# h moves to two PSUM banks, all low parts to GpSimd, the sums over dims to a VectorE tensor_reduce

### What does this kernel compute?

```python
e = stack([tbl_f[ids[:, f]] for f in range(39)], axis=1)     # 1024 x 39 x 16
h, outs = e, []
for i in range(3):                                           # three layers
    z = einsum('bfd,bgd->bfgd', e, h)
    cur = relu(einsum('bfgd,fgl->bld', z, W_i) + b_i)        # 128 maps
    if i != 2:
        h, direct = cur[:, :64], cur[:, 64:]
    else:
        direct = cur
    outs.append(direct)
zsum = concatenate(outs, axis=1).sum(-1)                     # the sums over dims
t = concatenate([zsum, dense_ctx], axis=1)                   # 1024 x 272
y = relu(relu(t @ W_top1 + b_top1) @ W_top2 + b_top2) @ W_top3
```

### Which lines change?

h1 and h2 no longer have SBUF tiles of their own: both layers share two PSUM banks, one straight and one turned, so that h of the next layer is written once the products of the last have read it. GpSimd makes all eight low parts of a chunk, with the gathers spread between them. Its folds are gone; VectorE sums over dims with one strided tensor_reduce per 128 x 512 tile, late in the next layer. The gathered rows have two buffers, and the top layers take their banks from the released ones. Which tiles are split stays the same.

```diff
-        emb = sb("emb", [P, GATHERS * D])
+        emb = [sb(f"emb{i}", [P, GATHERS * D]) for i in range(2)]
...
-        h1, h2 = sb("h1", [P, 2, CH]), sb("h2", [P, 2, CH])
         ps = [pb("ps_layer0"), pb("ps_layer1"), pb("ps_layer2")]
-        ps_m = [pb(f"ps_m{i}") for i in range(4)]
+        h = [pb("h_straight"), pb("h_turned")]
+        ps_m = [pb("ps_m"), ps[0], h[0], h[1]]
...
         @block.gpsimd
+            def split_lo(job, c, q):
+                wait_apart(pool, hi_made[PSPLIT], count(job, c))
+                nc.gpsimd.tensor_tensor(part(z_lo, job, c, q), z_of(job, c, q), part(z_hi, job, c, q).bitcast(F32),
+                                        ALU.subtract).then_inc(lo_made[PSPLIT], 1)
...
-                    sum_dims(0, sum01, r01, r01_made, r01_used, c)
-                    if not (last and q + 3 >= QS):
-                        gather(c + 3)
-                    sum_dims(1, sum2, r2, r2_made, r2_used, c)
+                    split_lo(lo1[0], c, q)
+                    if more:
+                        gather_rows(c + 3, q + 3)
+                    split_lo(lo1[1], c, q)
+                    split_lo(lo1[2], c, q)
+                    if more:
+                        gather(q + 3, 0, 3)
+                    if not end:
+                        split_lo(lo0[0], c, q)
+                    if more:
+                        gather(q + 3, 3, 6)
+                    split_lo(lo2[0], c, q)
+                    if more:
+                        gather(q + 3, 6, 8)
+                    split_lo(lo2[1], c, q)
+                    split_lo(lo2[2], c, q)
+                    if more:
+                        gather(q + 3, 8, GATHERS)
+                    split_lo(lo2[3], c, q)
...
         @block.scalar
+                    split_hi(splits2[1], c, q)
+                    if not end:
+                        act.wait_ge(z_made[half2.kind], count(half2, c))
+                        relu_h(0, jobs0[-1], c)
+                    for j in splits2[2:]:
                         split_hi(j, c, q)
                     if not end:
+                        act.wait_ge(z_made[jobs2[-1].kind], count(jobs2[-1], c))
+                        relu_h_turned(0)
                         for j in early:
                             split_hi(j, c + 1, q + 1)
                     relu2(c)
...
         @block.vector
-            def split_lo(job, c, q):
-                dve.wait_ge(hi_made, count(job, c))
-                k, rows = ring(job, c, q), job.parts
-                nc.vector.tensor_tensor(z_lo[k][0:rows, 0:job.n, :], z[SPLIT][k][0:rows, 0:job.n, :],
-                                        z_hi[k][0:rows, 0:job.n, :].bitcast(F32),
-                                        ALU.subtract).then_inc(lo_made, 1)
...
+            def sum_dims(total, r, made, made_before, used, c):
+                dve.wait_ge(made, made_before)
+                nc.vector.tensor_reduce(total[:, bass.ds(c * BC, BC)], r[:].rearrange("p (d b) -> p b d", b=BC),
+                                        mybir.AxisListType.X, ALU.add).then_inc(used, 1)
...
-                    layer(jobs1, c, q, h1, wait1)
+                    layer(jobs1, c, q, wait1, sum2_before)
                     if not (last and q == QS - 1):
                         layer0(jobs0, c, q, c + 1)
                     if not (last and q >= QS - 2):
-                        transpose_x(c + 2)
-                    layer(jobs2, c, q, h2, wait2)
+                        transpose_x(c + 2, i, q + 2)
+                    layer(jobs2, c, q, wait2, sum01_now)
```

More of the change, by code:

```diff
@@ L37 @@
 M1, M2 = 512, 256
-NAT, SPLIT = range(2)
-LAG = 1
+NAT, PSPLIT = range(2)
+KINDS = "NQ"
 EARLY = 1
@@ L54, in __init__ @@
         assert layer == 0 or self.tx + n <= TX
[L57 to L60, removed]
+GROUPS = {0: "N2 Q2 N2 N1",
+          1: "N2 Q2 N2 N2 Q2" + " N2 N2 Q2 N2 N2",
+          2: "N2 Q2 N2 N2 Q2" + " N2 Q2 N2 Q2 N2"}
 def layer_jobs(layer):
@@ L65, in layer_jobs @@
     for g in GROUPS[layer].split():
-        jobs.append(Job(layer, t, int(g[1]), "NS".index(g[0])))
+        jobs.append(Job(layer, t, int(g[1]), KINDS.index(g[0])))
         t += jobs[-1].n
@@ L77, in plan @@
     per = []
-    for kind in (NAT, SPLIT):
+    for kind in (NAT, PSPLIT):
         n = 0
@@ L114, in cin_tower @@
         rows_all = sb("rows_all", [P, CHUNKS, GATHERS], I32)
-        rows_now = sb("rows_now", [P, GATHERS], I32)
-        emb = sb("emb", [P, GATHERS * D])
+        rows_now = [sb(f"rows_now{i}", [P, GATHERS], I32) for i in range(2)]
+        emb = [sb(f"emb{i}", [P, GATHERS * D]) for i in range(2)]
         x_t = sb("x_t", [P, MI * TB])
@@ L120, in cin_tower @@
         x_quad = [sb(f"x_quad{i}", [P, TX, CH]) for i in range(2)]
[L121 to L124, removed]
+        kinds = (NAT, PSPLIT)
+        z_nat = [sb(f"z_nat{i}", [P, 2, CH]) for i in range(RING[NAT])]
+        z_pool = [sb(f"z_pool{i}", [P, 2, CH]) for i in range(RING[PSPLIT])]
+        z_hi, z_lo = [None] * 2, [None] * 2
+        for k in (PSPLIT,):
+            z_hi[k] = [sb(f"z_hi{k}_{i}", [P, 2, CH], F32R) for i in range(RING[k])]
+            z_lo[k] = [sb(f"z_lo{k}_{i}", [P, 2, CH], F32R) for i in range(RING[k])]
         r01 = sb("r01", [P, CH])
         r2 = sb("r2", [P, CH])
-        fold = sb("fold", [P, CH])
         sum01 = sb("sum01", [P, B])
-        sum2 = sb("sum2", [P, B])
-        dense = sb("dense", [DENSE, B])
+        sum2 = sb("sum2", [P, BC + B])
         bias = [sb(f"bias{i}", [P, 1]) for i in range(3)]
@@ L159, in cin_tower @@
         hid1 = [x_quad[0][:, s * 4:(s + 1) * 4, :] for s in range(2)]
-        hid2 = z[SPLIT]
-        h1, h2 = sb("h1", [P, 2, CH]), sb("h2", [P, 2, CH])
+        dense = x_quad[0][0:DENSE, 8:10, :].rearrange("p t n -> p (t n)")
+        hid2 = z_pool
         ps = [pb("ps_layer0"), pb("ps_layer1"), pb("ps_layer2")]
-        ps_m = [pb(f"ps_m{i}") for i in range(4)]
+        h = [pb("h_straight"), pb("h_turned")]
+        ps_m = [pb("ps_m"), ps[0], h[0], h[1]]
         ids_in = sem("ids_in")
@@ L176, in cin_tower @@
         rows_copied = sem("rows_copied")
-        emb_in = sem("emb_in")
+        emb_in = [sem(f"emb_in{i}") for i in range(2)]
         t_made = sem("t_made")
@@ L182, in cin_tower @@
         z_made = [sem(f"z_made{k}") for k in kinds]
-        hi_made = sem("hi_made")
-        lo_made = sem("lo_made")
+        hi_made = [sem(f"hi_made{k}") for k in kinds]
+        lo_made = [sem(f"lo_made{k}") for k in kinds]
         z_used = [sem(f"z_used{k}") for k in kinds]
@@ L191, in cin_tower @@
         r2_used = sem("r2_used")
-        folded = sem("folded")
         top_in = sem("top_in")
@@ L241, in x_rows, with z_of, part, top_bank @@
                            [[s * CH, n] for s, n in dims[:-1]] + [[1, run * CH]])
+        def z_of(job, c, q):
+            z = z_nat if job.kind == NAT else z_pool
+            return z[ring(job, c, q)][0:job.parts, 0:job.n, :]
+        def part(z, job, c, q):
+            return z[job.kind][ring(job, c, q)][0:job.parts, 0:job.n, :]
+        def top_bank(n):
+            return ps_m[n % 2] if n < TOP else ps_m[(n - TOP + 2) % 4]
         def x_tiles(j, q):
@@ L264, in _ @@
                 sp.dma_start(bias[i][:], b.rearrange("(p o) -> p o", o=1)).then_inc(small_in, 16)
-            sp.dma_start(dense[:], dense_t).then_inc(small_in, 16)
             def store_x(c):
@@ L299, in load_top @@
                 sp.dma_start(bt2, b_top2).then_inc(top_in, 16)
+                sp.dma_start(dense, dense_t).then_inc(top_in, 16)
             store_x(0)
@@ L340, in _ @@
         def _(pool):
-            pool.sem_inc(r01_used, 1)
-            pool.sem_inc(r2_used, 1)
+            pool.sem_inc(lo_made[PSPLIT], RING[PSPLIT])
             pool.wait_ge(ids_in, 32)
@@ L347, in _, with gather_rows @@
             pool.wait_ge(rows_made, 1)
[L349 to L353, removed]
+            def gather_rows(c, q):
+                if not (type(c) is int and c < 2):
+                    wait_apart(pool, t_made, c - 1)
+                nc.gpsimd.tensor_copy(rows_now[q % 2][:], rows_all[:, bass.ds(c, 1), :].rearrange(
@@ L354, in gather @@
                     "p o m -> p (o m)")).then_inc(rows_copied, 1)
                 wait_apart(pool, rows_copied, c + 1)
-                for m in range(GATHERS):
+            def gather(q, first, end):
+                for m in range(first, end):
                     nc.gpsimd.indirect_dma_start(
-                        out=emb[:, m * D:(m + 1) * D], out_offset=None, in_=table,
-                        in_offset=bass.IndirectOffsetOnAxis(ap=rows_now[:, m:m + 1].bitcast(U32), axis=0),
-                    ).then_inc(emb_in, 16)
+                        out=emb[q % 2][:, m * D:(m + 1) * D], out_offset=None, in_=table,
+                        in_offset=bass.IndirectOffsetOnAxis(ap=rows_now[q % 2][:, m:m + 1].bitcast(U32), axis=0),
+                    ).then_inc(emb_in[q % 2], 16)
@@ L362, in _ @@
             for c in range(3):
```

(169 more changed lines are left out.)

### What does the profiler show before the change?

The page is one execution under the profiler, slowest core; times in us unless marked ns, Lnnn a source line. Parts: engine busy times, 40 slices in busy tenths (PEclk is TensorE's granted clock), DMA queues, the critical chain, the costliest instruction groups (busy, mean ns, idle before and its releaser), DMA issues.

```text
span 1352.7 us, 15351 instructions
## 1 busy us (share of the span) xinstructions
PE 1274.2 (94%) x3608; PEld 675.4 (50%) x3608; DVE 1233.7 (91%) x1066; ACT 611.0 (45%) x759; POOL 731.1 (54%) x613
## 2 busy tenths in 40 slices
PE   0499999999998999999999999999999999999998
PEld 0255555555554555555555555455555555555542
DVE  0599999999998999999999999899999999999950
ACT  1245444455443445544444555444455544444532
POOL 5425566655554665556566655356665555562210
PEclk9999999999999999999999999999999999999999
DMA  7885566665555665555566655456665555566100
GB/s 131 158 165 113 123 126 139 140 129 110 108 111 105 138 140 124 110 108 111 114 136 139 140 119 111 85 111 136 138 140 122 109 111 109 116 138 137 33 0 1
DMA packets 70283, 156.73 MB, mean 116 GB/s; under 512 B 47404, under 2 KB 58156, under 8 KB 62423
## 3 DMA queue, kind: packets, MB, share of 16 engines
q1 hardware_dynamic: 60022, 153.86, 54.5%
q0 software_dynamic: 10240, 2.64, 1.6%
HBM read 152.57 MB, written 3.87 MB: 116 GB/s over the span
## 4 chain that ended last, share of the span: by engine, by line
PE 50%; DVE 21%; issue 15%; ACT 9%; POOL 3%; DMA 2%; DVEq 0%; ACTq 0%; POOLq 0%; SPq 0%
PE ps_layer L614 47%; DVE z L526 18%; ACT h L426 6%; DVE z_lo L534 3%; PE ps_m L634 3%; ACT z_hi L412 3%; POOL emb L357 2%; DMA emb<-table,rows_now 2%; POOL fold L374 0%; DMA bases_sb<-bases 0%; POOL fold L369 0%; ACT w_hi L402 0%; ACT z L446 0%; DVEq L524 0%; DVEq L522 0%
## 5 line engine op out<-in xcount | busy, mean ns | idle before, releaser
L614 PE MATMUL ps_layer<-z,w_all 128*128 128x512 f32 (+1 forms) x1984 | 898.1, 594 | 54.3 <-DVE z L526 54.3
L526 DVE TENSOR_TENSOR z<-x_quad,h 128x1024 f32<-128x1024 f32 x640 | 775.6, 1259 | 11.5 <-ACT h L419 6.1
L614 PEld LDWEIGHTS ps_layer<-z,w_all 128*128 128x128 f32 (+1 forms) x1984 | 377.1, 190 | 431.7 <-issue 389.5
L412 ACT ACTIVATE z_hi<-z 128x1024 fp32r<-128x1024 f32 (+1 forms) x256 | 270.8, 1058 | 651.6 <-DVE z L526 624.6
L357 POOL DMA_INDIRECT emb<-table,rows_now x320 | 427.8, 1337 | 137.9 <-issue 111.8
L534 DVE TENSOR_TENSOR z_lo<-z,z_hi 128x1024 fp32r<-128x1024 f32 (+1 forms) x256 | 331.3, 1294 | 8.2 <-ACT z_hi L412 8.1
L614 PE MATMUL ps_layer<-z_hi,w_hi 128*128 128x512 f32 (+1 forms) x512 | 279.8, 546 | 19.6 <-DVE z_lo L534 18.0
L369 POOL TENSOR_TENSOR fold<-r 128x256 f32<-128x256 f32 x64 | 78.1, 1221 | 379.3 <-ACT r L472 345.0
L614 PE MATMUL ps_layer<-z_lo,w_hi 128*128 128x512 f32 (+1 forms) x512 | 203.1, 397 | 0.0
L614 PE MATMUL ps_layer<-z_hi,w_lo 128*128 128x512 f32 (+1 forms) x512 | 202.3, 395 | 0.0
L426 ACT ACTIVATE h<-ps_layer,bias 32x512 f32<-32x512 f32 x256 | 173.9, 679 | 4.0
(11 more groups left out here) (23 smaller groups left out, 119.4 us busy)
## 6 DMA issues: line engine op xcount, KB each, us to landing
x_quad<-x_rows SPq DMA_DIRECT2D x128, 640.0 KB, 13.7
x_shift<-x_rows SPq DMA_DIRECT2D x96, 546.0 KB
x_self<-x_rows SPq DMA_DIRECT2D x96, 78.0 KB
x_rows<-x_t SPq DMA_DIRECT2D x352, 10.0 KB, 1.4
emb<-table,rows_now POOLq DMA_INDIRECT x320
w_all<-w SPq DMA_DIRECT2D x12, 160.0 KB, 7.2
w_all<-w SPq DMA_DIRECT2D x4, 144.0 KB, 7.3
x_rows<-x_t SPq DMA_DIRECT2D x32, 8.0 KB, 1.4
```

What stands on the lines that cost most here:

```text
L412: nc.scalar.activation(z_hi[k][0:job.parts, 0:job.n, :], z[kind][k][0:job.parts, 0:job.n, :], ACT.Copy).then_inc(hi_made, 1)
L526: nc.vector.tensor_tensor(z[job.kind][k][0:rows, 0:job.n, :], x, h.rearrange("p (o n) -> p o n", o=1).broadcast_to([rows, job.n, CH]), ALU ...
L614: mm = nc.tensor.matmul(ps[bank][:], w[0:rows, at + t, :], v[0:rows, t, :], start=j is jobs[0] and t == 0 and p == 0, stop=j is jobs[-1] a ...
```

### How fast was the old version?

| | |
|---|---|
| time, median of 3 runs (lowest to highest) | 1357.77 us (1352.73 to 1359.83) |
| profiled execution: time, span | 1354.55 us, 1352.7 us |
| TensorE busy over the span | 1274.2 us (94%) |
| VectorE busy over the span | 1233.7 us (91%) |
| ScalarE / GpSimd busy over the span | 611.0 us (45%) / 731.1 us (54%) |
| VectorE / TensorE / GpSimd busy from 680 to 720 us | 39.74 / 39.55 / 24.26 of 40 us |
| the same from 400 to 440 us | 34.25 / 36.09 / 18.44 of 40 us |
| z products of layers 1 and 2 on VectorE | 640, mean 1259 ns |
| gathers started by GpSimd | 320, mean 1337 ns |
| granted TensorE clock | 0.999 |

### Faster or slower?

About level: a run takes 0.32% more time than it did.

The changed kernel takes 1360.02 us (median of 20 runs, 1357.06 to 1364.25) against 1354.74 us (20 runs) for the kernel before: a ratio of 1.0032, 95% interval 1.0021 to 1.0043. It is a third of a per cent slower, although VectorE's busy time fell from 1233.7 to 985.0 us.

The account below looks back on a forecast made before the run. VectorE bounds the kernel before, TensorE after: 32 us of TensorE's waits and 10 us of gather stalls won, some 10 of these 42 given back, 1354.55 - 32 = 1322 us, range 1300 to 1352 us.

Parts of the forecast that it names:

- what bounds the kernel: Middle of the run: VectorE bounds the kernel before, busy 39.74 of 40 us, with TensorE just behind it.
- TensorE's floor: Per chunk: 31 plain tiles and 8 split pairs make 37.8 us of TensorE work; the missing 1.0 us is waiting.
- The loads: Per chunk: VectorE falls to some 30 us; GpSimd takes 34 us, its subtractions 2.6 us each at most, below TensorE's 37.8.
- the condition that h in PSUM spares GpSimd and VectorE each other: GpSimd's 34 us per chunk hold if h in PSUM spares it collisions with VectorE, read from gathers' mean of 1337 ns.
- I give back some 10 us of the 42: Start of layer 2: each low part lands over 1 us later on GpSimd, losing some 10 us of the 42 gained.
- The late chain: Start of layer 2: relu, product, high part, low part take about as long as TensorE's layer 0; some 10 us lost.
- the stalls on late gathers: VectorE busy only 34 of 40 us from 400 to 440 us; second buffer should mostly remove these, some 10 us.

### Why was the prediction wrong?

The prediction was 1322 us, 1300 to 1352, with TensorE as the new bound. Measured are 1360.02 us.

**Right: what bounds the kernel, and TensorE's floor.** The forecast was that VectorE bounds the kernel before, and that TensorE's own work is 37.8 us a chunk, 1.0 us below the period. With two changes of order (VectorE makes the first split product of layer 2 before the plain one, GpSimd starts the last two gathers of a chunk after its last low part) TensorE's waits go, and the changed kernel runs at 37.79 us a chunk and takes 1321.88 us.

**Right: the loads.** VectorE was put at some 30 us a chunk; it is busy 985.0 us in all, 30.8 for each of 32 chunks. A low part was put at 2.6 us at most on GpSimd and takes 2.38. A sum over dims takes 1.05 us where about 0.75 was assumed, in time that VectorE has to spare.

**Right: the condition that h in PSUM spares GpSimd and VectorE each other.** With h put into SBUF, the changed kernel took 1623.5 us in one run, against 1360.02: the 640 products of layers 1 and 2 rose from 1.21 to 1.99 us in the mean and the gathers' starts from 1.01 to 1.66 us. The Trainium skill ("GPSIMD Engine Reference", section 1, Specifications) states that GpSimd's SBUF interfaces are shared with VectorE, with contention for VectorE instructions that have two SBUF inputs. These runs agree, and they show that here VectorE pays most: one product beside two low parts took 5.75 us.

**Wrong: the step "I give back some 10 us of the 42".** Of a gain of 42 us (32 of TensorE's waits, 10 of stalls on gathers) 10 were to be lost because each low part lands later on GpSimd; 37 were. This is the main cause of the outcome. GpSimd was priced by its sum over a chunk, which fits (at most 34 us estimated, against 37.8 us of TensorE). But it does not get the work evenly. Four of the eight low parts and four gathers stand in layer 2, and GpSimd does them in order without a pause: 14.2 us from the start of the first low part to the end of the fourth. That series cannot start before relu, relu, plain product, split product and high part are through, 5 us after the first of these relus begins. So TensorE starts the first split pair of layer 2 late (6.36 us after layer 0's pair, for 5.70 us of work) and the fourth too (4.22 us after the third, for 3.09), and makes up only a part of it in between. The chunk takes 38.98 us, 1.19 us above the floor of 37.79, where the low parts on VectorE had lost 0.97; 31 x 1.19 is 37 us, not 10.

The late chain was seen, and for the chain by itself 10 us was about right: with the last two gathers out of the series a chunk takes 38.17 us and loses 0.38 us, 12 us in all. The term that was put at nothing is the gathers inside the series: once it starts late, the two ahead of the fourth low part cost 38.98 - 38.17 = 0.81 us a chunk, 25 us.

The runs show that this is the cause and not a companion: moving two gathers behind the fourth low part, with nothing else changed, gives 1335.75 us; changing only the order of VectorE's first two products of layer 2 gives 1324.19 us; both give 1321.88 us. The gains do not add up, since the second change starts the series earlier and thereby lands its fourth low part earlier too.

**Right in size, open in cause: the stalls on late gathers.** About 10 us were to be won; two distances of the kernel before are 8.7 us too long, and none of the changed one. But GpSimd in the profile before twice pauses between two gathers, 12.88 us before the start at 422.74 and 11.78 before that at 858.39, for which no releaser is named. The longest idle time ahead of a gather in the changed kernel is 1.0 us. So the pauses themselves are gone, and the second buffer is not shown to be what helped. This was not tried apart.

**Not counted: the end.** After the last split pair of layer 0 the profiled execution of the changed kernel takes 106.9 us instead of 99.8. The first of the top layers has two banks where it had four, and ScalarE reads the first only after its work for layer 2, so TensorE waits 3.01 us there; then its granted clock falls, as told below. The wait is read from the trace, no run took it apart. What the clock costs can be told from two kernels with the same, shorter wait of 1.88 us: with the split product first and the clock lowered the end takes 105.5 us, with the gathers moved as well and the clock kept it takes 100.6 us. So about 5 of the 7 us are the lower clock, and not all of that is due to the change: the kernel before has a mean granted clock of 0.999 in its profiled execution, but of 0.992 to 0.997 in six of the seven runs made beside the experiments.

So about 39 us were won, the share of VectorE's relief that TensorE could use (31 x 0.97 = 30 us) and the stalls (8.7 us), and 37 us of new waits for GpSimd, 7 us at the end and 1 us at the start took them back: 6 us lost by these rounded terms, 5.1 us between the two profiled spans, 5.3 us between the medians.

### What carries over to other kernels?

When work moves to an engine that runs in order, price it where it is needed: list what stands in its queue between the operand that comes last and the consumer that waits first, and not only its sum over the loop. Here that engine was busy 69% and still set the time. Two edits that cost nothing, the critical operand first and the work that nobody waits for behind the series, were worth 38 us; the relief of the old bound alone gained nothing (1360.02 against 1354.74 us). If such an engine shares memory access with another, the place of one operand (PSUM or SBUF) can decide more than the split of the work: 1360 against 1623.5 us.

### What was not expected of the hardware?

TensorE's granted clock fell in the top layers of the changed kernel. Its timeline and two windows (busy us and instructions of PE, PEld, DVE, ACT, POOL; then granted clock, DMA share, GB/s):

```profile
1296.76 1.36 PE L657 MATMUL ps_m<-x_quad,x_shift 16*128 16x512 f32 x2 [3.01 <-ACT x_quad L463]
1298.05 3.39 PE L657 MATMUL ps_m<-sum,x_shift 128*128 128x512 f32 x4
```

```profile
1296.80:1301.30 4.50, 4.50 (x6) 1.42 (x6) 0.87 (x1) 0.48 (x1) 0.00 (x0) 0.62 0.00 0
...
1335.00:1341.00 6.00, 6.00 (x8) 1.95 (x8) 0.00 (x0) 0.00 (x0) 0.00 (x0) 0.50 0.00 0
```

The first fall, to a mean of 0.62, follows the wait of 3.01 us: four matmuls take 3.39 us that took 1.98 just before. In the second, at 0.50 (1.2 of 2.4 GHz), TensorE had been at work since 1327.94, from 1329.75 on with matmuls of 16 rows among those of 128. The kernel before runs the same sequence at 1.00 in its profiled execution. So does the changed one with both changes of order, after a wait of 1.88 us, while the one with only the split product first fell to 0.50 after the same wait. So a wait of this length can be followed by the lower clock and need not be; what decides is open.
